# Spreading the x hats by column of sources, with two more tap chunks ahead of the first band and the second image's chain two bands earlier

**Trace summary.** The page is one execution under the profiler, slowest core; times in us unless marked ns, Lnnn a source line. Parts: engine busy times, 40 slices in busy tenths (PEclk is TensorE's granted clock), DMA queues, the critical chain, the costliest instruction groups (busy, mean ns, idle before and its releaser), DMA issues.

```text
span 654.7 us, 7398 instructions; the slowest of 8 cores (642.2 to 654.7 us)
## 1 busy us (share of the span) xinstructions
PE 485.2 (74%) x2334; PEld 309.3 (47%) x2334; DVE 336.3 (51%) x691; ACT 222.1 (34%) x449; POOL 189.0 (29%) x405
## 2 busy tenths in 40 slices
PE   0399679999259910699998887994584898489991
PEld 0343225555143300366776653541363676377781
DVE  3303557889886820776766852421242545154514
ACT  0265303434310120144445541222142465245343
POOL 1100007576442630163554630202021143111200
PEclk9999959999579965699999997996598999889996
DMA  8375503230000027544455575102656566655402
GB/s 247 99 165 138 128 0 84 71 97 9 0 3 1 13 46 93 86 86 82 76 81 88 89 99 85 29 4 53 100 85 90 88 93 95 84 102 92 145 0 103
DMA packets 17571, 51.17 MB, mean 78 GB/s; under 512 B 5836, under 2 KB 9985, under 8 KB 14978
## 3 DMA queue, kind: packets, MB, share of 16 engines
q1 hardware_dynamic: 17526, 50.62, 41.2%
HBM read 32.50 MB, written 5.69 MB: 58 GB/s over the span
## 4 chain that ended last, share of the span: by engine, by line
PE 47%; DMA 20%; SPq 11%; DVE 10%; issue 7%; ACT 4%; POOL 1%; ACTq 0%; POOLq 0%; DVEq 0%
DMA fields<-hats 14%; PE pair L1652 8%; PE pair L1664 7%; PE pair L1617 5%; PE pair L1634 5%; SPq L782 4%; PE pair L1581 4%; PE pair L1703 4%; SPq L814 4%; PE pair L1618 4%; DMA hats<-hats_x 3%; PE pair L1675 2%; SPq L795 2%; DVE fields L1394 2%; DMA k_im<-in_hat_w 1%
## 5 line engine op out<-in xcount | busy, mean ns | idle before, releaser
L1039 ACT ACTIVATE fields<-pair 128x225 f32<-128x225 f32 (+2 forms) x208 | 88.3, 430 | 180.1 <-PE pair L1652 178.9
L1703 PE MATMUL pair<-far,hat_w 119*121 119x280 f32 (+1 forms) x180 | 83.3, 465 | 86.8 <-DVE fields L1394 81.2
L1652 PE MATMUL pair<-fields,gT 121*128 121x225 f32 (+2 forms) x416 | 134.3, 407 | 2.6 <-ACT fields L1039 2.2
L1394 DVE SCALAR_TENSOR_TENSOR fields<-pair,fields 121x280 f32<-121x280 f32 (+1 forms) x180 | 83.1, 477 | 95.3 <-DMA fields<-hats 70.9
L1664 PE MATMUL pair<-fields,def_w 128*128 128x280 f32 (+2 forms) x378 | 127.0, 425 | 0.7 <-ACT fields L1039 0.7
L1703 PEld LDWEIGHTS pair<-far,hat_w 119*121 119x121 f32 x180 | 34.7, 194 | 122.9 <-DVE fields L1394 102.9
L1275 DVE SCALAR_TENSOR_TENSOR xp<-pair,gw,vp 128x448 f32<-128x448 f32 x119 | 78.4, 679 | 21.8 <-PE pair L1618 20.5
L1652 PEld LDWEIGHTS pair<-fields,gT 121*128 121x128 f32 x416 | 71.6, 196 | 16.6 <-ACT fields L1039 7.8
L1664 PEld LDWEIGHTS pair<-fields,def_w 128*128 128x128 f32 x378 | 71.3, 195 | 13.5 <-ACT fields L1039 4.9
L887 POOL TENSOR_TENSOR y_im<-y_im,xp 128x448 f32<-128x448 f32 x42 | 44.8, 1067 | 85.2 <-DVE xp L1281 81.4
L1405 DVE COPY gT<-pair 121x512 f32<-121x512 f32 (+1 forms) x60 | 36.1, 601 | 53.3 <-PE pair L1675 47.2
(11 more groups left out here) (163 smaller groups left out, 597.7 us busy)
## 6 DMA issues: line engine op xcount, KB each, us to landing
fields<-hats SPq DMA_DIRECT2D x176, 108.3 KB
fields<-hats SPq DMA_DIRECT2D x44, 173.2 KB
stage<-xp SPq DMA_DIRECT2D x48, 130.2 KB, 2.5
stage<-xp SPq DMA_DIRECT2D x72, 72.2 KB, 2.1
x<-in_x SPq DMA_DIRECT2D x2, 896.0 KB, 6.6
hats<-hats_x SPq DMA_DIRECT2D x16, 108.3 KB
out<-d_im SPq DMA_DIRECT2D x1, 1568.0 KB, 8.8
x<-in_x SPq DMA_DIRECT2D x2, 672.0 KB, 8.5
```

Source lines behind the costliest of these rows:

```text
L1039: nc.scalar.activation(to, src, ACT.Copy, scale=-1.0).then_inc(slot_read.sem, 1)
L1394: nc.vector.scalar_tensor_tensor(to, bank[BANKS["hats", q][0][0]][0:SRC, 0:columns(q // TAPS)], 0.0, to, ALU.min, ALU.mult).then_inc(p_rea ...
L1652: last = mm(bank[BANKS["sample", i, k][0][0]][:, u * n:(u + 1) * n], gT[:, j, :], s_of(i)[:, t0:t0 + nt, :, across((j,))], start=True, sto ...
L1703: mm(bank[BANKS["hats", q][0][0]][0:SRC, 0:columns(g)], hat_w[:, t % HAT_TAPS, :], far_hats(g)[:, t // HAT_TAPS], start=True, stop=True).t ...
```

**Starting point.**

| what | value |
|---|---|
| time, median of 3 runs | 658.66 us (655.46 to 658.91) |
| time of the profiled execution | 656.46 us |
| its span, slowest core | 654.7 us (cores 642.2 to 654.7) |
| TensorE busy | 485.2 us, 74% |
| VectorE busy | 336.3 us, 51% |
| ScalarE busy | 222.1 us, 34% |
| GpSimd busy | 189.0 us, 29% |
| chain that ended last, by engine | PE 47%, DMA 20%, SyncE queue 11%, VectorE 10% |
| chain, `fields<-hats` transfers | 14% |
| DMA queue of SyncE | 50.62 MB, 41.2% of 16 engines' span |

**Task.**

```python
def reference(x, ...):
    x = x + L0(_gn(x), ...)        # involution-like block: 9 taps weighted per pixel, attention
    x = x + L1(_gn(x), ...)        # deformable convolution, group norm, relu
    return x                       # x: [16, 128, 56, 56] float32

# L0, the part that is called "taps": y = sum over 9 taps of shifted v times w
y = (patches * wexp).sum(axis=2)
y = relu(bn(y)); gap = (y + k).mean((2, 3)); ...
# L1: a 3x3 convolution gives (dy, dx) per tap and pixel; four corners are sampled there
offset = conv(x, offset_w) + offset_b
py, px = base_y + off[:, :, 0], base_x + off[:, :, 1]
samp = corner(y0, x0, (1-ty)*(1-tx)) + corner(y0, x0+1, (1-ty)*tx) \
     + corner(y0+1, x0, ty*(1-tx)) + corner(y0+1, x0+1, ty*tx)
out = einsum('bkhwc,ock->bohw', samp, weight)
```

**Modification.** The 11 transfers of a spread are cut the other way. Before, transfer r wrote the 11 neighbouring partitions 11r to 11r+10 from all 11 lines; now transfer c writes the partitions c, c+11, ..., c+110, all from line c. Five tap chunks of the second image, not three, stand ahead of the first band, the two added ones behind the first image's last offsets; all that is placed by the number of chunks left moves up two bands. The first distances and hats of the second image are no longer made at its first band but, as for any other band, one and two bands ahead, and SyncE's queue moves the second image's offsets before the spread of the first image's last band.

```diff
-    first = [("dist", g, 1), ("dist", g + 1, 1), ("dist", g, 0), ("hats", q)] if q % (TILES * TAPS) == 0 else []
-    ahead = [("hats", q + 1)] if (q + 1) % (TILES * TAPS) else []
+    first = [("dist", g, 1), ("dist", g + 1, 1), ("dist", g, 0), ("hats", q)] if q == 0 else []
+    ahead = [("hats", q + 1)] if q + 1 < BANDS * TAPS else []
     for a, lead in ((0, 1), (1, 2)):
-        if t == HATS_AT[a] and g % TILES + lead < TILES:
+        if t == HATS_AT[a] and g + lead < BANDS:
             ahead += [("dist", g + lead, a)]
...
-EARLY = 3
+EARLY = 5
+BESIDE_OFF = 3
...
     for c in range(EARLY):
+        if c == BESIDE_OFF:
+            beside_off = len(early)
         early += tap(1, c, *range(TAPS))
...
-            out += early[(u - 2) * len(early) // (steps - 2):(u - 1) * len(early) // (steps - 2)]
+            out += early[(u - 2) * beside_off // (steps - 2):(u - 1) * beside_off // (steps - 2)]
         if t == TAPS - 1:
             out += [("off_split", 0, i)]
+    out += early[beside_off:]
...
-                for r in range(WIN):
-                    sp.dma_start(to[r * WIN:(r + 1) * WIN], lines_x(g).rearrange("(c n) -> c n", c=WIN)).then_inc(hats_x_in[g % FIELDS].sem, 16)
+                lines = lines_x(g).rearrange("(c n) -> c n", c=WIN)
+                for c in range(WIN):
+                    sp.dma_start(to[c:SRC:WIN], lines[c:c + 1].broadcast_to([WIN, TAPS * columns(g)])
+                                 ).then_inc(hats_x_in[g % FIELDS].sem, 16)
...
-            for n in range(IMAGES):
-                load_coords(n)
-                move_offsets(n, parts_of[n], R_of[n])
-                store_hats(n * TILES)
-                for g in range(n * TILES, (n + 1) * TILES):
-                    spread_hats(g)
-                    if g + 1 < (n + 1) * TILES:
-                        store_hats(g + 1)
+            load_coords(0)
+            move_offsets(0, parts_of[0], R_of[0])
+            store_hats(0)
+            for g in range(BANDS):
+                if g == TILES - 1:
+                    load_coords(1)
+                    move_offsets(1, parts_of[1], R_of[1])
+                spread_hats(g)
+                if g + 1 < BANDS:
+                    store_hats(g + 1)
```

**After the run.** New time over old: 0.927, so faster.

The kernel after takes 609.56 us (median) against 657.41 us of the kernel before, timed beside it: a ratio of 0.927 (95% interval 0.923 to 0.931), 48 us less. The profiled execution of after has a span of 607.3 us on its slowest core (602.8 to 607.3 us). TensorE is busy 483.2 us, as before, now 80% of the span: no work has gone, only idle time.

What follows compares the result with a forecast made beforehand. It took TensorE as the limit in the bands, except where the chain runs through the x hats' spread. Boundary 15, taps 11, edge bands 21 and other spreads 2 made 49 us, so about 610 us, 8 in 10 between 588 and 642.

Steps and rivals of the forecast that it cites:

- the largest term: Edge-band spreads: transfers held up by writing the same few neighbouring partitions; three bands each stall some 7 us less (21).
- the case that the rate stayed: Spread of the x hats: if its rate merely stayed, some 635 us for the kernel; no separate chance given.
- The prediction's way to a slower kernel: Spread transfers all read one DRAM line; if that halved the rate, 5-row spreads take some 20 us, kernel about 700.
- The rate's step: Edge-band spreads: writing over the whole height should bring about 1.6 times the rate, from 83 GB/s against a load's 136.
- The edge bands: Three edge bands, waiting for their spreads: each stalls some 7 us less, 21 us together.
- The boundary between the images: Second image's chain starts two bands ahead and overlaps bands; most of TensorE's 17.5 us idle goes, counted as 15.
- Two more tap chunks in the hole: Before the first band: about 11.5 us of VectorE products move into the 32 us hole; bands lose as much.
- the first band's later start: First distances stand behind the taps, some 6 us later; a first spread about 8 us shorter pays for it.

**Why the prediction was right, and which of its terms were not.**

The prediction, 610 us, was met: 609.6 us. Its reason for the largest term was also met; two smaller terms were off in opposite directions, and that the sum came within 1 us is luck.

The terms are about the bands of rows of the deformable convolution: ten for each of two images, of 5 rows, or of 8 at an image's edge (an edge band). A band's spread is the 11 transfers that copy its x hats (the weights that depend on a source's column) from a small store in DRAM to 121 partitions of SBUF; VectorE's products, and behind them TensorE, wait for it.

**The main cause is the spread of the x hats to every eleventh partition.** With that alone the kernel took 621.0 us where the kernel before took 653.9 us: 33 of the 48 us. With everything else of the change but the old spread it took 638.9 us, 29 us more than the full change. The prediction had said some 635 us for the case that the rate stayed, which this is. It read the low rate (83 GB/s in the edge bands' stretches) as transfers that all write the same few partitions. That is what the runs show. Written to every eleventh partition, an edge band's spread took 7.6 to 7.7 us from the start of its last issue, whether it read one line or all eleven. Written to eleven neighbours it took 20.1 to 20.6 us, again from either source. The prediction's way to a slower kernel, all transfers reading one line of DRAM, did not come about: in the form of the change, 608.5 us from all lines against 609.6 us from one.

The Trainium skill, in "SBUF — State Buffer", section "Door 1: The DMA port swizzle", offers a reason: DMA bandwidth depends on how many of 16 SBUF ports the written partitions reach, with about 27 GB/s for one. By its table eleven neighbours reach 3 or 4 ports, for an estimate of 82 to 109 GB/s, and every eleventh partition reaches 7 or 8, for an estimate of 190 to 218. The 85 GB/s measured before agree, and so does the direction of the change, but the 128 GB/s measured after are below its estimate; the ports themselves are seen in no run here.

**The rate's step was forecast as 1.6, and measured 1.51.** The whole edge spread fell from 23.06 to 15.24 us. The forecast came from one load of 896 KB that landed in 6.6 us. With 1,024 bytes to the KB that is 139 GB/s and not 136, so a step of 1.7; and the same load took 8.2 us in the kernel after. It was a loose yardstick, and that it came so near is partly luck. From the start of the last issue the transfers shrank much more (18.59 to 7.56 us), but part of that was paid back at the queue: an issue mostly costs 0.72 us with the strided partitions and 0.28 to 0.42 us in the kernel before, so eleven take 8 us instead of 5. The prediction did not reckon with the issue.

**The edge bands were counted at 21 us, and that held.** VectorE's waits for the spreads of the three later edge bands went from 24.3 to 1.7 us with the faster spread alone. In all, that alone took 28.9 us off the bands (358.3 to 329.4 us from first to last product), where the prediction had 21 + 2 us, and 15 at the boundary besides: 22.6 of it are these waits at the edge bands, 2.6 the wait at the boundary, and 3.7 are in neither. Shorter stores of x hats go with it: the queue's waits for them fell from 79.5 to 20.5 us. What they are worth by themselves no run shows.

**The boundary between the images was counted at 15 us for starting the second image's chain of distances, x hats, store and spread earlier. Its wait did fall by 12.7 us, but the terms overlap.** VectorE's wait there went from 16.7 us to 14.1 us with the faster spread alone, to 9.7 us with the taps ahead (which bring the second image's offsets two bands earlier, so that their moves leave the stall), and to 4.0 us with the chain made ahead. What the chain across the boundary adds on its own is the difference between 615.2 and 609.6 us; by ratios to the kernel before it is 0.942 against 0.927, so 6 to 10 us. What is left is a queue: 21 moves of offsets at 0.74 us each stand in front of the spread of the first image's last band.

**Two more tap chunks in the hole, the stretch before the first band in which TensorE mostly waits, were counted at 11 us off the bands, with the first band's later start (6 us) paid by its faster spread (8 us).** With the taps added to the faster spread, the bands became 13.8 us shorter (329.4 to 315.6 us), of which 4.4 are the boundary's wait above. VectorE's first product came 8.2 us later, counted from the first image's first offset (62.0 to 70.2 us), against 8.6 us that the faster spread had gained there (70.6 to 62.0). So the two did cancel, but the hole was not free: of the 13.8 us, 8.2 were paid back. In the kernel after, the chain that ended last runs through the added taps before it comes to the first distances (PE L1698): products on VectorE and four of GpSimd's additions one behind the other, some 5 us, which the prediction did not count:

```profile
239.28 1.27 DVE xp L1283 x2
...
240.65 1.08 POOL y_im L895
...
244.28 1.27 POOL y_im L895
...
248.33 0.38 PE pair L1698
```

Net, the taps brought 621.0 to 615.2 us; the intervals of those two ratios (0.944 to 0.955 and 0.938 to 0.946) still touch, while the stages show the trade.

The sum held because the undercounted spread (28.9 against 23 us) and taps (13.8 against 11) made up for the boundary, of which only 7.3 us (315.6 to 308.3) were left once the others had acted. The prediction had counted its waits by place, and by place they fit better (12.7 us for 15 at the boundary); as gains of one edit each, in this order, they do not.

**What to carry to other kernels.**

When a queue's transfers are slow although the DMA engines look busy, ask which partitions one transfer writes: the same bytes from the same lines took 15.2 us instead of 23.1 us when each transfer's rows were spread over the height of SBUF. Read a transfer from its first issue, not its last, since a cut that moves faster may cost more to issue (here 8 us for eleven instead of 5). Work moved into a hole is free only if nothing that ends the hole stands behind it in an engine's order, and terms that shorten the same wait are not to be added as if each were alone.

**What the runs showed of the hardware that was not expected.**

- The issue of one transfer of 11 rows on SyncE's queue took 0.72 us with partitions 11 apart and 0.35 us with neighbours, on both sources. Why is not shown.
- Written to every eleventh partition, reading one line of DRAM eleven times at once was as fast as reading eleven lines: 7.56 us from the start of the last issue from one line, 7.68 us from all. Written to neighbours it took 20.62 us from one and 20.10 us from all, in one execution each.
- A small store seems to be delayed by the transfers ahead of it: in the kernel before, the queue waited up to 18.8 us for a store of x hats, where one at the image boundary, with no spread ahead of it, took 2.2 us. With only the spread made faster the longest such wait was 6.6 us.
